# A graph-sum and expert kernel: the experts' bias as one product over high and low parts, and the summed rows turned by transposes

### What is the reference?

```python
n = layernorm(x)
x = x + relu((segment_sum(n[src], dst) + n) @ weight1)
t = layernorm(x)
probs = softmax(t @ router_w.T)
rw, re = top_k(probs, 2);  rw = rw / rw.sum(-1)
combine[row, re] = rw                      # (N, 8), two entries a row
out = t
for e in range(8):
    h = gelu(t @ w1[e] + b1[e])
    out = out + combine[:, e:e+1] * (h @ w2[e] + b2[e])
return x + out
```

### What was edited?

The combine weights (8 columns a tile) are written three times into 72 columns: the rounded value in columns 0 to 7 and 32 to 39, the rest in columns 64 to 71. The bias lies in rows 0 to 7 and 64 to 71 rounded and in rows 32 to 39 as the rest; all other rows are zero. One fp32r product over 72 rows replaces the fp32 product over 8. The summed rows are turned by `transpose` in place of a product with the identity, and the tile's own rows are accumulated onto that as before. Two routing steps and six set-up steps of VectorE and two small loads are added.

```diff
 FAR = 1 << 20
-SETUP_STEPS = 1 + 14
+SETUP_STEPS = 21
 NEWTON = 3
...
 LN_STEPS = SQRT_STEPS + 1
-ROUTE_STEPS, FRONT_STEPS = 7, 3 + SQRT_STEPS
+ROUTE_STEPS, FRONT_STEPS = 9, 3 + SQRT_STEPS
+BIAS_ROWS = 72
 
...
         b1_sb = sbuf("b1_sb", EXPERTS * HALVES)
-        b2_sb = sbuf("b2_sb", D, F32, EXPERTS)
+        b2_raw, b2_sb = sbuf("b2_raw", D, F32, BIAS_ROWS), sbuf("b2_sb", D, F32R, BIAS_ROWS)
         dst_f = sbuf("dst_f", (GROUPS + 1) * CHUNKS)
...
         comb_a, comb_b, comb = (sbuf(n, 2 * EXPERTS) for n in ("comb_a", "comb_b", "comb"))
-        comb_t = sbuf("comb_t", P2, F32, EXPERTS)
+        comb_parts = sbuf("comb_parts", 2 * BIAS_ROWS, F32R)
+        comb_t = sbuf("comb_t", P2, F32R, BIAS_ROWS)
 
...
                              gw.rearrange("(k p) d -> p k d", p=P)),
-                            (b1_sb[:, :], b1), (b2_sb[:, :], b2)):
+                            (b1_sb[:, :], b1), (b2_raw[0:8, :], b2), (b2_raw[32:40, :], b2), (b2_raw[64:72, :], b2)):
                 sp.dma_start(buf, ap).then_inc(consts, 16)
...
             own(v.memset(comb[:, :], 0.0))
+            own(v.memset(comb_parts[:, :].bitcast(F32), 0.0))
+            own(v.memset(b2_sb[:, :].bitcast(F32), 0.0))
             own(v.memset(tok_hi[:, :].bitcast(F32), 0.0))
...
             own(v.tensor_scalar(ident16[:, :], node_row[:, :], part_col[:, 0:1], None, ALU.is_equal))
-            v.wait_ge(consts, 16 * 6)
+            v.wait_ge(consts, 16 * 8)
             own(v.tensor_copy(group_max_f, group_max_i))
...
             own(v.tensor_copy(parts[:, :, 0, :], raw))
+            for at in (0, 64, 32):
+                own(v.tensor_copy(b2_sb[at:at + EXPERTS, :], b2_raw[at:at + EXPERTS, :]))
             v.wait_ge(set_up, n)
+            low_rows = slice(32, 32 + EXPERTS)
+            own(v.tensor_tensor(b2_sb[low_rows, :], b2_raw[low_rows, :], b2_sb[low_rows, :].bitcast(F32), ALU.subtract))
             own(v.tensor_tensor(parts[:, :, 1, :], raw, parts[:, :, 0, :].bitcast(F32), ALU.subtract))
...
                 routed(v.tensor_tensor(comb[:, :], comb_a[:, :], comb_b[:, :], ALU.add), m, 7)
+                both = comb[:, :].rearrange("p (h e) -> p h e", h=2)
+                bias_parts = comb_parts[:, :].rearrange("p (h c) -> p h c", h=2)
+                high = bias_parts[:, :, 0:64].rearrange("p h (s c) -> p h s c", s=2)[:, :, :, 0:EXPERTS]
+                routed(v.tensor_copy(high, both.unsqueeze(2).to_broadcast([P, 2, 2, EXPERTS])), m, 8)
+                routed(v.tensor_tensor(bias_parts[:, :, 64:64 + EXPERTS], both,
+                                       bias_parts[:, :, 0:EXPERTS].bitcast(F32), ALU.subtract), m, 9)
 
...
                         into = ps_t[:, k * P2 + h * P:k * P2 + (h + 1) * P]
-                        pe.matmul(into, agg[:, h * D + k * P:h * D + (k + 1) * P], ident[:, :],
-                                  start=True, stop=False)
+                        pe.transpose(into, agg[:, h * D + k * P:h * D + (k + 1) * P], ident[:, :])
                         for s in (0, 1):
...
                             mm = pe.matmul(into, self_rows[:, at:at + P], ident16[:, :],
-                                           start=False, stop=(s == 1))
+                                           start=False, stop=(s == 1), skip_group_check=True)
                 mm.then_inc(agg_sum, 1)
...
                     for h in (0, 1):
-                        mm = pe.transpose(ps_t[0:EXPERTS, h * P:(h + 1) * P],
-                                          comb[:, h * EXPERTS:(h + 1) * EXPERTS], ident[:, :])
+                        mm = pe.transpose(ps_t[0:BIAS_ROWS, h * P:(h + 1) * P],
+                                          comb_parts[:, h * BIAS_ROWS:(h + 1) * BIAS_ROWS].bitcast(F32), ident[:, :])
                     mm.then_inc(comb_td, 1)
...
                         act.wait_ge(comb_td, m + 1)
-                        act.activation(comb_t[:, :], ps_t[0:EXPERTS, 0:P2], ACT.Copy).then_inc(comb_tr, 1)
+                        act.activation(comb_t[:, :], ps_t[0:BIAS_ROWS, 0:P2], ACT.Copy).then_inc(comb_tr, 1)
                     act.wait_ge(h_done, m * EXPERTS + e + 1)
```

### What did one profiled run look like?

One profiled execution on the slowest core, in us unless ns is written; L12 is line 12 of the kernel. 1 busy time (PEld: TensorE's weight loads), 2 busy tenths in 40 slices (PEclk: granted clock), 3 DMA queues, 4 the chain that ended last, 5 costly groups with the idle time before them and its releaser, 6 DMA issues.

```text
span 2146.0 us, 54975 instructions
## 1 busy us (share of the span) xinstructions
PE 1916.7 (89%) x13652; PEld 1610.4 (75%) x13653; DVE 1574.3 (73%) x4307; ACT 759.5 (35%) x1576; POOL 1506.6 (70%) x1577
## 2 busy tenths in 40 slices
PE   0036999999999999999999999999999999999999
PEld 0004888888888888888888878777878778778778
DVE  8887777777777777777777767676766666666666
ACT  6754333333333333333333333333333333333334
POOL 7367666666777777777777777777777777777750
PEclk9999999999999999999999999999999999999999
DMA  8855444445444544454544444444444444444430
GB/s 285 304 158 151 140 129 129 134 127 143 130 132 138 146 138 145 138 146 137 146 134 139 141 129 140 140 134 133 138 134 132 137 132 132 134 132 129 134 105 16
DMA packets 211658, 302.78 MB, mean 141 GB/s; under 512 B 90024, under 2 KB 157616, under 8 KB 211632
## 3 DMA queue, kind: packets, MB, share of 16 engines
q0 software_dynamic: 75264, 205.62, 33.1%
q1 hardware_dynamic: 116256, 66.46, 11.0%
q10 hardware_dynamic: 20112, 30.41, 4.1%
HBM read 263.29 MB, written 39.06 MB: 141 GB/s over the span
## 4 chain that ended last, share of the span: by engine, by line
POOL 39%; PE 37%; issue 15%; DVE 4%; DMA 2%; ACT 1%; POOLq 1%; DVEq 0%; SPq 0%; ACTq 0%
POOL arena L389 34%; PE sums L829 9%; PE ps_h_even L861 6%; PE ps_h_odd L861 6%; PE ps_y_odd L877 6%; PE ps_y_even L877 5%; POOL raw L389 5%; PE ps_t L904 2%; DMA arena<-in_x 1%; PE ps_t L949 1%; PE ps_t L891 1%; PE ps_t L914 1%; DVE stats L449 1%; DMA feature_table<-arena 1%; DVE arena L502 1%
## 5 line engine op out<-in xcount | busy, mean ns | idle before, releaser
L389 POOL DMA_INDIRECT arena<-feature_table,idx x1372 | 1310.9, 955 | 505.2 <-issue 413.2
L829 PE MATMUL sums<-arena,onehot 128*128 128x512 f16 x1708 | 439.7, 387 | 83.0 <-DMA arena<-feature_table,idx 46.3
L565 DVE SCALAR_TENSOR_TENSOR onehot<-node_wide,tile_base,dst_f 128x512 f32 x491 | 359.0, 748 | 107.0 <-issue 67.7
L1060 ACT ACTIVATE ps_h_odd<-ps_h_odd,b_sb 128x256 f32<-128x256 f32 x400 | 161.8, 445 | 561.6 <-PE ps_h_odd L861 561.6
L829 PEld LDWEIGHTS sums<-arena,onehot 128*128 x1708 | 156.7, 98 | 251.6 <-issue 135.0
L1060 ACT ACTIVATE ps_h_even<-ps_h_even,b_sb 128x256 f32<-128x256 f32 x400 | 162.2, 444 | 497.4 <-PE ps_h_even L861 497.4
L668 DVE TENSOR_TENSOR hid_lo<-ps_h_odd,hid_hi 128x512 fp32r<-128x512 f32 x200 | 138.1, 690 | 158.1 <-ACT hid_hi L1065 157.1
L668 DVE TENSOR_TENSOR hid_lo<-ps_h_even,hid_hi 128x512 fp32r<-128x512 f32 x200 | 137.6, 688 | 102.3 <-ACT hid_hi L1065 100.9
L861 PE MATMUL ps_h_even<-tok_hi,w_hi 128*128 128x256 f32 x800 | 192.5, 322 | 7.4 <-issue 5.7
L861 PE MATMUL ps_h_odd<-tok_hi,w_hi 128*128 128x256 f32 x800 | 191.2, 320 | 0.5 <-issue 0.5
L684 DVE SCALAR_TENSOR_TENSOR base_acc<-ps_y_even,comb,base_acc 128x256 f32<-128x256 f32 x402 | 174.6, 475 | 6.4 <-DVE comb L663 0.2
(11 more groups left out here) (136 smaller groups left out, 3709.8 us busy)
## 6 DMA issues: line engine op xcount, KB each, us to landing
arena<-feature_table,idx POOLq DMA_INDIRECT x1372
out<-acc_out ACTq DMA_DIRECT2D x51, 256.0 KB
arena<-in_x SPq DMA_DIRECT2D x14, 896.0 KB, 7.3
feature_table<-arena ACTq DMA_DIRECT2D x14, 896.0 KB, 7.3
edge_sums<-staged SPq DMA_DIRECT2D x98, 128.0 KB
self_rows<-feature_table SPq DMA_DIRECT2D x49, 256.0 KB
agg<-edge_sums SPq DMA_DIRECT2D x49, 256.0 KB
x<-in_x SPq DMA_DIRECT2D x49, 256.0 KB
```

The lines of the kernel that those rows point to most:

```text
L389: pool.indirect_dma_start(into, None, table, bass.IndirectOffsetOnAxis(ap=idx[:, c:c + 1], axis=0)).then_inc(row_in[u], 16)
L565: v.scalar_tensor_tensor(onehot[:, bass.ds(at, CHUNKS * P)].rearrange("p (c n) -> p c n", n=P), node_wide[:, 0:P].unsqueeze(1).to_broadcas ...
L829: mm = pe.matmul(sums[:, bass.ds(b, 2 * D)], onehot[:, bass.ds(a + j * P, P)], row, start=(first and j == 0), stop=False, skip_group_check ...
L1060: g = act.activation(ps_h[e & 1][:, f * P2:(f + 1) * P2], ps_h[e & 1][:, f * P2:(f + 1) * P2], ACT.Gelu, bias=b1_sb[:, e * HALVES + f:e * ...
```

### What were the times without the change?

| | |
|---|---|
| median time | 2146.51 us |
| the profiled execution: its time, its span | 2148.15 us, 2146.0 us |
| TensorE (PE) busy | 1916.7 us (89%) |
| GpSimd (POOL) busy, without the 0.30 us between two gathers | 1506.6 us (70%) |
| VectorE (DVE) busy | 1574.3 us (73%) |
| ScalarE (ACT) busy | 759.5 us (35%) |
| chain of waits: GpSimd, TensorE, issue | 39%, 37%, 15% |
| GpSimd waited for TensorE, and for indices | 30.1 us, 17.7 us |
| gathers started from 2000 to 2090 us, after 2090 us | 62, 0 |
| granted TensorE clock | 0.998 |

### What did the forecast say?

TensorE was taken to bound the first eleven rounds with experts and the tail, GpSimd the later rounds. Sum: 2146.5 - 15.4 - 2.2 + 1.3 = 2130 us, range 2124 to 2139 us.

### Did it help?

The edit saved 0.74% of the run time.

| | before | after |
|---|---|---|
| median time | 2146.46 us | 2130.74 us (2129.91 to 2134.16) |
| ratio, 95% interval | 1 | 0.9926 (0.9914 to 0.9938) |
| span of the profiled execution | 2146.0 us | 2127.7 us |
| TensorE busy, matmuls recorded | 1916.7 us, 13652 | 1867.0 us, 13356 |
| VectorE busy, instructions | 1574.3 us, 4307 | 1592.8 us, 4413 |

The kernel is 15.7 us faster (0.74%). The two profiled executions differ by 18.3 us: the one before took 1.7 us more than the median (2148.15 us), the one after 0.8 us less (2129.91 us). TensorE's busy time fell by 49.7 us, about three times as much as the time.

What follows compares the result with a forecast made beforehand.

Steps and rivals of the forecast that it cites:

- Two engines take turns: Main loop: TensorE bounds the first eleven rounds with experts (38.9 us against GpSimd's 35 us), GpSimd the later rounds (40 us).
- The gain of a unit: TensorE's work in every unit: the cheaper transposing of summed rows and bias product save net 1.4 us a unit.
- The turning: Transposing a unit's summed rows: four blocks at 0.095 us each in place of 0.28 us save about 0.7 us.
- The bias: A unit's experts' bias: two fp32r passes (0.40 us) in place of four fp32 passes (1.13 us) save about 0.75 us.
- Which rounds count: Main loop: the saving shortens the time only in 11 TensorE-bound rounds, 11 x 1.4 = 15.4 us; the other 37 wait for gathers.
- The tail: Behind the last gather: two bias products and one transposing of summed rows, together 2.2 us less.
- The set-up: Ahead of TensorE's first round: six more vector steps cost about 1.3 us.
- The two routing steps: VectorE in each unit: two more steps, about 0.5 us with their waits, fall where VectorE has slack.

### Why was the prediction right, and which terms were off?

A round is one pass of the main loop, with one unit (a pair of row tiles) in it. "The turning" is the transposing of a unit's summed rows, "the bias product" the experts' bias for a unit, "the tail" what follows the start of the last gather.

The main cause: the change takes 1.5 us from TensorE in every one of some 50 units, about 73 us in all, but it moves the end only where GpSimd waits for TensorE, in some 11 rounds ahead of 600 us, and in the tail. In the other 37 rounds GpSimd starts a gather every 1.25 us without a break (160 in 200 us, before and after), and what TensorE saves there it later waits for rows. With a quarter of most groups' gathers left out, so that TensorE sets the pace everywhere, the same change is worth 71.95 us in place of 15.7 us.

- **Two engines take turns.** The prediction had TensorE as the bound in the first eleven rounds (to about 630 us; the eighth group of 512 edges was gathered early there) and GpSimd behind that. The first gather of round 12, the first round with eight groups to gather, came 14.8 us sooner (628.8 to 614.0 us); from there to the last gather the time moved by 1.0 us only (1446.9 to 1445.9 us). Shown.
- **The gain of a unit, forecast 1.4 us.** Measured 1.50 us at the first unit, and 1.46 us a round in the pair of kernels with a quarter of most groups' gathers left out. The two halves were not as forecast. The turning was put at 0.7 us (four blocks of 0.28 - 0.095 us) and gave 0.60 us: a transpose among fp16 products holds its place for 0.115 us, not for the 0.095 us of four in a row, and the first of the four old blocks had cost 0.22 us, not 0.28 us. The bias was put at 0.75 us, from the shown durations of 1.13 and 0.40 us, and gave 0.90 us. By the distance to the next start the two are 1.06 and 0.24 us, which is 0.82 us; the other 0.08 us is a stall ahead of the old fp32 product that went too. The two misses nearly cancel.
- **Which rounds count, forecast 11 x 1.4 = 15.4 us.** In the profiles 15.3 us arise between the first turning (200.9 and 201.4 us) and the first gather of round 12. TensorE itself needed 433.9 us before and 417.9 us after for the eleven rounds from there to its twelfth turning, 16.0 us less, or 1.45 us a round. So the count of rounds and the 1.4 us a round both held. Why GpSimd, which follows TensorE, got 15.3 us of the 16.0 us stays open.
- **The tail, forecast 2.2 us.** Measured 2.5 us (70.3 to 67.8 us behind the start of the last gather).
- **The set-up, forecast 1.3 us.** Right, though the pair of profiles does not show it at first sight: the first turning moved by 0.5 us only. Four of the six new steps of VectorE stand between the last store of the first stage (the table of normalised rows) and TensorE's first product; the other two fill buffers at the very start. Before, then after:

```profile
114.00 0.34 ACTq L1002 DMA_DIRECT2D feature_table<-arena  x1
114.71 1.87 PE L799 MATMUL ps_t<-self_rows,ones_col 98*1 98x512 f32 x2 [114.71 <-DVE self_rows L547]
```

```profile
113.09 0.34 ACTq L1015 DMA_DIRECT2D feature_table<-arena  x1
115.07 1.86 PE L813 MATMUL ps_t<-self_rows,ones_col 98*1 98x512 f32 x2 [115.07 <-DVE self_rows L555]
```

The distance grew from 0.71 to 1.98 us, by 1.27 us; it is 0.71 to 0.72 us in all three profiles without the steps and 1.97 to 1.98 us in all three with them. What varies is the stage ahead of it, which ended at 113.1 to 116.0 us, and in the pair it ended 0.9 us sooner after the change. The first turning scatters with it: 200.9, 200.1 and 200.6 us without the steps, 201.4, 203.8 and 202.7 us with them.
- **The two routing steps, forecast 0.5 us, free.** They are two short instructions of VectorE behind the combine weights `comb`. In the second unit, before and then after:

```profile
245.00 0.18 DVE L663 TENSOR_TENSOR comb<-comb_a,comb_b 128x16 f32<-128x16 f32 x1
245.31 0.88 DVE L684 SCALAR_TENSOR_TENSOR base_acc<-ps_y_even,comb,base_acc 128x256 f32<-128x256 f32 x2
```

```profile
244.39 0.17 DVE L671 TENSOR_TENSOR comb<-comb_a,comb_b 128x16 f32<-128x16 f32 x1
244.59 0.18 DVE L675 CAST comb_parts<-comb 128x32 fp32r<-128x32 f32 x1
244.81 0.17 DVE L676 TENSOR_TENSOR comb_parts<-comb,comb_parts 128x16 fp32r<-128x16 f32 x1
245.21 0.87 DVE L698 SCALAR_TENSOR_TENSOR base_acc<-ps_y_even,comb,base_acc 128x256 f32<-128x256 f32 x2 [0.23 <-DVE comb_parts L676]
```

The next instruction starts 0.82 us behind `comb` in place of 0.31 us, and these are also the medians over the 50 units, so the steps delay VectorE by 0.5 us as forecast. TensorE does not feel it: from 200 to 610 us it waits for VectorE neither before nor after, and with fewer gathers the whole change still gave 1.46 of its 1.50 us a round.

The sum, 2130 us, lay 0.7 us from the measured 2130.74 us. That it came so close is luck, since single runs scatter by 4 us and the errors of the two halves of a unit's gain cancel; the split into rounds that count and rounds that do not is what the runs bear out.

One view could have misled. The chain of waits of the kernel before runs through TensorE until about 940 us, which would make eighteen or nineteen rounds that count, about 28 us:

```profile
by line: PE sums L829 25.2%; PE ps_h_even L861 16.5%; PE ps_y_even L877 15.5%; PE ps_h_odd L861 14.4%; PE ps_y_odd L877 14.4%; PE ps_t L904 3.5%; PE ps_t L949 3.2%; PE ps_t L891 2.1%; PE ps_t L914 1.6%; PE ps_t L927 1.4%; PE ps_t L895 0.9%;
```

That is the chain from 800 to 900 us. It names who released last, not how much room there is: GpSimd's waits for TensorE from 595 to 1000 us sum to 4.3 us, each 0.3 us at most, no longer than its usual gap of 0.30 us between two gathers:

```profile
POOL arena L389 <- PE sums L829: 4.0, 13, 0.3
...
POOL raw L389 <- PE sums L829: 0.3, 1, 0.3
```

So a faster TensorE has next to nothing to gain there: from the first gather of round 12 to the last gather it gained 1.0 us.

The twentieth turning shows where such a gain goes, before and then after:

```profile
944.23 0.39 PE L891 MATMUL ps_t<-ident,agg 128*128 128x128 f32 x2
```

```profile
916.84 0.27 PE L905 MATMUL ps_t<-ident,agg 128*128 128x128 f32 x1
```

Here TensorE is 27.4 us ahead of the kernel before, at the last turning only 15.7 us (2091.97 and 2076.24 us). Behind 600 us it still has rows in hand that were gathered ahead, and works on at its own pace: its rounds are as long as in the pair with fewer gathers until about 1130 us before and 917 us after the change. Then the lead is used up and it waits for GpSimd.

### What carries over to other kernels?

When two engines share a loop, count the starts of the slower, steady one in each stretch (here 144 gathers in 200 us, then 160) and book a gain of the other engine only for the stretches in which that count is below its maximum, plus the part behind its last start. Where the faster engine only works off a lead, being quicker brings its waits forward and gains nothing. To learn what a saving is worth by itself, lighten the engine that hides it in a pair of kernels and compare the pair. Cost short matmuls by the distance between starts, and the idle share of TensorE by counts or weight loads, not by matmul busy time.

### What did the runs show of the hardware?

A 128x128 fp32 transpose occupies TensorE for 0.095 us between starts when four follow one another and 0.115 us between fp16 products; the product with the identity that it replaced took 0.28 us of the same place. A single transpose is shown with a duration of 0.27 to 0.28 us. The Trainium skill, "TensorE: Matmul & The Clock Gate", section "Part 4: PE-mode transpose", gives about 275 ns for a bf16 transpose within a kernel; the shown duration agrees (here fp32), but most of it overlaps the neighbours, as the distances of 0.095 and 0.115 us show.

An fp32r product of 256 columns over 72 rows starts the next after 0.12 us, as over 128 rows; fp32 over 8 rows took 0.53 us (1.06 us for two).

The granted clock in the records did not match the speed of the products in the set-up. From 160 to 190 us it stands at 1.00 (2.4 GHz) before and 0.50 (1.2 GHz) after, while TensorE mostly waited for the one-hot matrices in both:

```profile
160.00:190.00 30.00, 8.26 (x19) 2.56 (x20) 26.49 (x79) 18.43 (x26) 23.91 (x21) 1.00 0.59 178
```

```profile
160.00:190.00 30.00, 7.39 (x17) 2.18 (x17) 27.11 (x80) 18.96 (x27) 23.79 (x20) 0.50 0.58 176
```

Yet four walk products took 1.88 us in both, against 1.03 us later in the loop:

```profile
161.18 1.88 PE L829 MATMUL sums<-arena,onehot 128*128 128x512 f16 x4 [5.56 <-DVE onehot L565]
```

```profile
161.68 1.88 PE L843 MATMUL sums<-arena,onehot 128*128 128x512 f16 x4 [5.56 <-DVE onehot L573]
```

So the lower mean clock of the kernel after (0.977 against 0.998) cost nothing in this stretch. From 1000 to 2000 us it stands at 0.97 to 0.99, where TensorE waits for gathers anyway.
